# Second layer of a graph network: one shared flag for far edges, gathered products between the first two counts, copies in two halves

**Profiler page.** One profiled execution on the slowest core, in us unless ns is written; L12 is line 12 of the kernel. 1 busy time (PEld: TensorE's weight loads), 2 busy tenths in 40 slices (PEclk: granted clock), 3 DMA queues, 4 the chain that ended last, 5 costly groups with the idle time before them and its releaser, 6 DMA issues.

```text
span 2998.7 us, 83630 instructions
## 1 busy us (share of the span) xinstructions
PE 2448.5 (82%) x21481; PEld 1786.9 (60%) x21482; DVE 2822.2 (94%) x5734; ACT 2453.5 (82%) x5640; POOL 2136.2 (71%) x2200
## 2 busy tenths in 40 slices
PE   6677777777777777777777777776899999999998
PEld 5455555555555555555555555554677777777777
DVE  8899999999999999999999999998899999999998
ACT  6788888888888888888888888886777777777775
POOL 6677777777777777777777777775766666666664
PEclk9899999999999999999999999997999999999999
DMA  4232332323323323233323233232455555555553
GB/s 111 57 92 76 92 94 76 92 81 89 92 80 89 92 76 93 84 84 92 88 82 92 78 92 92 76 92 92 123 154 157 152 158 153 157 151 158 152 158 112
DMA packets 227275, 315.49 MB, mean 105 GB/s; under 512 B 115456, under 2 KB 176065, under 8 KB 214721
## 3 DMA queue, kind: packets, MB, share of 16 engines
q1 hardware_dynamic: 158370, 274.80, 28.1%
q0 software_dynamic: 68864, 40.21, 9.6%
HBM read 192.39 MB, written 122.41 MB: 105 GB/s over the span
## 4 chain that ended last, share of the span: by engine, by line
PE 40%; issue 17%; POOL 14%; DVE 13%; DMA 6%; ACT 6%; DVEq 2%; SPq 1%; ACTq 0%; POOLq 0%
POOL z_split L518 14%; PE banks L917 12%; PE banks L998 11%; PE last_bank L974 9%; DMA z_split<-table,idx 4%; DVE space_edges L1282 4%; ACT space_keys L675 3%; PE banks L891 3%; DVE space_keys L1489 2%; ACT space_nodes L765 2%; DMA idx<-in_src 2%; DVE h_split L1384 2%; DVE space_edges L1275 1%; PE banks L903 1%; DVE space_edges L1498 1%
## 5 line engine op out<-in xcount | busy, mean ns | idle before, releaser
L518 POOL DMA_INDIRECT z_split<-table,idx x1564 | 1521.5, 973 | 521.4 <-issue 478.7
L917 PE MATMUL banks<-w_sb,space_edges 128*128 128x256 f32 x3136 | 786.7, 395 | 295.6 <-DVE space_edges L1282 293.0
L917 PEld LDWEIGHTS banks<-w_sb,space_edges 128*128 128x128 f32 x3136 | 594.8, 196 | 453.5 <-ACT space_edges L651 184.0
L568 POOL DMA_INDIRECT z_split<-table,idx x588 | 575.0, 978 | 284.7 <-issue 151.7
L822 PE MATMUL win_bank<-onehot,space_keys 128*32 128x128 f32 x3128 | 377.8, 274 | 155.6 <-DVE space_keys L1314 155.4
L660 ACT ACTIVATE space_edges<-neg_iota,places 128x128 f32<-128x128 f32 x1564 | 476.5, 395 | 0.0
L822 PEld LDWEIGHTS win_bank<-onehot,space_keys 128*32 128x32 f32 x3128 | 325.6, 110 | 232.6 <-DVE acc_sb L1232 227.0
L687 ACT ACTIVATE space_nodes<-banks 128x396 bf16<-128x396 f32 x576 | 285.3, 495 | 207.5 <-PE banks L903 202.9
L1293 DVE TENSOR_REDUCE space_keys<-space_edges 128x256 f32<-128x2048 f32 x196 | 444.5, 2268 | 0.0
L998 PE MATMUL banks<-space_keys,is_part 128*128 128x396 bf16 x1788 | 390.5, 335 | 55.9 <-DVE space_keys L1489 24.9
L765 ACT ACTIVATE space_edges<-banks 128x1188 bf16<-128x1188 f32 x298 | 334.9, 1162 | 115.6 <-PE banks L998 115.3
(11 more groups left out here) (142 smaller groups left out, 3279.4 us busy)
## 6 DMA issues: line engine op xcount, KB each, us to landing
pre_table<-space_nodes SPq DMA_DIRECT2D x96, 1188.0 KB
places<-pre_table SPq DMA_DIRECT2D x288, 396.0 KB
z_split<-table,idx POOLq DMA_INDIRECT x2152
space_keys<-in_edge_t SPq DMA_DIRECT2D x196, 128.0 KB
idx<-in_src SPq DMA_DIRECT2D x196, 4.0 KB
sh<-in_sh SPq DMA_DIRECT2D x196, 16.0 KB
table<-h_split SPq DMA_DIRECT2D x5, 384.0 KB, 2.3
x_nm<-in_x SPq DMA_DIRECT2D x1, 1568.0 KB, 6.8
```

The lines of the kernel that those rows point to most:

```text
L518: pool.indirect_dma_start(out=z[j][:, t, :], out_offset=None, in_=table_dram, in_offset=bass.IndirectOffsetOnAxis(ap=idx[j][:, t:t + 1], a ...
L568: pool.indirect_dma_start(out=z_split[u][:, t, :], out_offset=None, in_=table_2, in_offset=bass.IndirectOffsetOnAxis(ap=idx[u][:, t:t + 1] ...
L917: mm = pe.matmul(w_ps[q][:, t, :], hid[q][:, t * P:(t + 1) * P], w2_sb[:, :], start=True, stop=True)
```

**Starting point.**

| what | value |
|---|---|
| time, median of 3 runs | 3000.12 us (2996.69 to 3000.52) |
| the profiled execution: its time, its span | 3000.46 us, 2998.7 us |
| busy share of the span: PE, DVE, ACT, POOL | 82%, 94%, 82%, 71% |
| PE busy in tenths, slices 28 and 29 of 40 (layers change) and after | 6 6, then 9 8 9 9 9 9 9 9 9 9 9 8 |
| mean granted clock of TensorE | 0.979 |

**Computes.**

```python
def _L1_gnn_ref(feat, eps, edge_src, edge_dst):          # feat: 12500 x 32, float32
    neigh = jax.ops.segment_sum(feat[edge_src], edge_dst, num_segments=feat.shape[0])
    return (1.0 + eps) * feat + neigh

h = jnp.maximum(_layernorm(x, axis=-1), 0.0)
x = x + _L1_gnn_ref(h, L1_gnn_eps, src, dst)
```

**Modification.** Three things in the second layer. The per-pair flag that guards the rare far edges is replaced by the maximum over all pairs, computed once in the first layer and read once by TensorE and once by VectorE. For pairs 2 and up the gathered products, their wait for the gather and VectorE's addition move from after tile 3 to after tile 0 (addition two tiles later); the counted window stays after tile 3 and its addition at the end; the one-hots for the gathered tiles are written at the end of the pair before. The copies of the stored counts view their 1,584 columns as two halves of each row (2 x 33 x 24 in place of 33 x 48).

```diff
+ONEHOTS_AT = 4
 def windows_at(i):
+    return placed_at(i) if isinstance(i, int) and i < FIRST_PRE else 0
+
+def placed_at(i):
     return len(online_tiles(i)) - 3
...
# TensorE, second_layer
-                    if k == 0:
-                        flag = pe.value_load(table[0:1, i, ANY_COL:ANY_COL + 1], min_val=0, max_val=1)
...
                     if k == windows_at(i):
                         pe.wait_ge(s_z[1][u], 16 * GATHERED * (n + 1))
                         pe.wait_ge(s_onehot[1], len(HALVES) * (i + 1))
-                        if not isinstance(i, int) or i >= 1:
+                        if isinstance(i, int) and i >= 1:
                             pe.wait_ge(s_acc[1], i)
                         if not isinstance(i, int) or i >= 3:
                             pe.wait_ge(s_counted_acc, i - 2)
-                        if not isinstance(i, int) or i >= 2:
-                            pe.wait_ge(s_counted_sb, i - 1)
                         with pe.If(flag):
                             far_sums(1, i, 0, z_split[u], 2 * i, far_flag(1, i, 0))
                             far_sums(1, i, 1, z_fallback, 2 * i + 1, far_flag(1, i, 1))
                         window_sums(1, z_split[u], onehot_2[u], GATHERED)
-                        if not isinstance(i, int) or i >= 2:
-                            counted_window(i, u)
+                    if k == placed_at(i) and (not isinstance(i, int) or i >= 2):
+                        pe.wait_ge(s_acc[1], i + 1)
+                        counted_window(i, u)
...
+            pe.wait_ge(s_any_far, 1)
+            flag = pe.value_load(any_far[0:1, 0:1], min_val=0, max_val=1)
# VectorE, columns (first layer)
+                dve.tensor_reduce(any_far[:, :], table[0:1, :, ANY_COL], AX.X, ALU.max).then_inc(s_any_far, 1)
# VectorE, pre_copy
-                dve.tensor_copy(counts[u][:, rows, 0:PRE * SPAN], pre_sb[:, rows, :]).then_inc(s_pre_copied, 1)
+                dve.tensor_copy(counts[u][:, rows, 0:PRE * SPAN].rearrange("p s (h c) -> p h s c", h=2),
+                                pre_sb[:, rows, :].rearrange("p s (h c) -> p h s c", h=2)).then_inc(s_pre_copied, 1)
# VectorE, second_layer
-                    if t < len(HALVES):
+                    if isinstance(i, int) and i == 0 and t < len(HALVES):
                         one_hot(i, u, t)
+                    if 0 <= t - ONEHOTS_AT < len(HALVES):
+                        one_hot(i + 1, 1 - u, t - ONEHOTS_AT)
...
                     if t == windows_at(i) + 2:
                         if not isinstance(i, int) or i >= 3:
                             dve.wait_ge(s_counted_acc, i - 2)
-                        if old:
-                            dve.wait_ge(s_counted_win, i - 1)
                         add_gathered(i, gathered_base)
-                        if old:
-                            dve.wait_ge(s_acc[1], i + 1)
-                            add_counted(i, counted_base)
-
-                    if t == 0:
-                        flag = dve.value_load(table[0:1, i, ANY_COL:ANY_COL + 1], min_val=0, max_val=1)
+                    if t == placed_at(i) + 2 and old:
+                        dve.wait_ge(s_acc[1], i + 1)
+                        add_counted(i, counted_base)
...
+            dve.wait_ge(s_any_far, 1)
+            flag = dve.value_load(any_far[0:1, 0:1], min_val=0, max_val=1)
```

More of the change, by code:

```diff
@@ L179, in build @@
         flags = [sb(f"flags{k}", [1, PAIRS, 2]) for k in range(2)]
+        any_far = sb("any_far", [1, 1], I32)
         fallback_flags = sb("fallback_flags", [1, PAIRS])
@@ L300, in build @@
         s_flags = sem("s_flags")
+        s_any_far = sem("s_any_far")
         s_eps = sem("s_eps")
@@ L1546, in second_layer @@
                             dve.wait_ge(s_counted_acc, i - 2)
-                        if old:
-                            dve.wait_ge(s_counted_win, i - 1)
                         add_gathered(i, gathered_base)
-                        if old:
-                            dve.wait_ge(s_acc[1], i + 1)
-                            add_counted(i, counted_base)
-                    if t == 0:
-                        flag = dve.value_load(table[0:1, i, ANY_COL:ANY_COL + 1], min_val=0, max_val=1)
+                    if t == placed_at(i) + 2 and old:
+                        dve.wait_ge(s_acc[1], i + 1)
+                        add_counted(i, counted_base)
                     if t == windows_at(i):
                         gathered_base = base_of(i, 0)
-                    if t == windows_at(i) + 1 and old:
+                    if t == placed_at(i) + 1 and old:
                         counted_base = base_of(i - 2, BASE_COL)
+            dve.wait_ge(s_any_far, 1)
+            flag = dve.value_load(any_far[0:1, 0:1], min_val=0, max_val=1)
             dve.wait_ge(s_keys, 6)
```

**Predicted.** TensorE's idle time was taken as the bound: 0.37 us times 96 pairs, 36 us, giving 2964 us at most, with GpSimd allowing about that. Most of it, 31 us, was expected: 2969 us, range 2952 to 2988 us.

**Effect.** New time over old: 0.9873, so faster.

The changed kernel takes 2962.42 us (2960.45 to 2964.05), beside 2999.23 us of the kernel before: a ratio of 0.9873, 95% interval 0.9861 to 0.9884, 36.8 us less. The profiled executions took 2960.45 and 3000.46 us.

What follows compares the result with a forecast made beforehand.

Steps and rivals of the forecast that it cites:

- TensorE's idle time: Second layer, TensorE ahead of its counts: at most 0.37 us a pair times 96 pairs, 36 us, can be won.
- the moved products: Second layer, TensorE: gathered products fill the place where it waits for ScalarE, 1.17 us between two pairs in the chain.
- cheaper copies: VectorE, ahead of the one-hots: each copy falls from 0.962 to 0.71 us, 0.75 us less for three, ending TensorE's second wait.
- GpSimd's cycle: GpSimd, per pair: six gathers 5.8 us, issue 1.5 us, about 1 us to the next pair; 8.3 to 8.4 us.
- the flag read: VectorE, once a pair: the change removes this read; no size was given.
- TensorE's waits: From 2400 to 2900 us, 21.2 us idle: more than half follows ScalarE's emptying of a bank, some VectorE's one-hots.
- The rival: Moved products wait for VectorE's window addition; 0.25 us more TensorE rest a pair gives 3024 us; chance of slower 0.07.

**Why the number came out right and the reasons did not.**

The forecast was 2969 us, in a range of 2952 to 2988; 2962.42 us came. The forecast took TensorE's idle time in the second layer as the ceiling, and expected the moved products and cheaper copies to win most of it. That the number fits is luck: the gain came from a part that it had not priced, and it stopped at GpSimd's cycle and not where TensorE's idle time ran out.

**The main cause is VectorE's read of the flag.** Taken out of each pair of the kernel before and made once, with all else left, it gave 2962.72 us in place of 2998.57: as much as the whole change. TensorE's read taken out alone gave 2998.86 beside 2999.07 us: nothing. In the kernel before, the read (line 1555) shows in VectorE's queue, from 2400 to 2900 us, by the minimum, median and maximum of each record's nanoseconds:

```profile
L1555 DVEq FUSED_REGOPS  x114: 75/132/190, 2401.3 to 2896.6; - x114
L1555 DVEq TENSOR_LOAD <-table x57: 300/309/317, 2401.4 to 2896.2; - x57
L1555 DVEq SEQ_ASSERT  x57: 23/23/33, 2402.0 to 2896.8; - x57
```

A load of 0.31 us, two register operations of 0.26 us together and a check of 0.02 us stand in the queue, 0.6 us a pair, and the next instruction of VectorE starts behind them. They counted as no busy time. What follows is the next tile's one-hots. The timeline of VectorE in the kernel before, from the place matrix ahead of the read to the one-hots behind it:

```profile
2604.99 0.27 DVE L1504 TENSOR_SCALAR place<-iota_part,column 120x128 f32<-120x128 f16 x1
2605.68 0.26 DVE L1487 TENSOR_SCALAR is_part<-iota_part,src_part 128x128 bf16<-128x128 f16 x1 [0.41 <-PE banks L998]
2605.84 0.66 DVE L1489 TENSOR_SCALAR space_keys<-iota_key,key 128x1188 bf16<-128x1188 f16 x1
```

With TensorE's read alone taken out, the gap is still there:

```profile
2600.83 0.28 DVE L1507 TENSOR_SCALAR place<-iota_part,column 120x128 f32<-120x128 f16 x1
2601.52 0.25 DVE L1490 TENSOR_SCALAR is_part<-iota_part,src_part 128x128 bf16<-128x128 f16 x1 [0.41 <-PE banks L998]
```

With VectorE's read alone taken out, it is gone:

```profile
2608.51 0.28 DVE L1507 TENSOR_SCALAR place<-iota_part,column 120x128 f32<-120x128 f16 x1
2608.70 0.25 DVE L1490 TENSOR_SCALAR is_part<-iota_part,src_part 128x128 bf16<-128x128 f16 x1
```

Over 2300 to 2860 us the mean distance from the place matrix to the one-hots was 0.61 us before and 0.20 us with VectorE's read gone, 0.41 us less; the cycle fell from 8.84 to 8.41 us, 0.43 us less. Times 96 pairs that is 41 us, and about 36 us were measured. The distance and the cycle agree because VectorE had no slack behind the gap to take it up: from 2400 to 2900 us of the kernel before it stood idle for 35.0 us, 16.5 us behind this read, 10.6 us at the end of the loop's trip and 7.9 us between its two additions.

VectorE read two more registers in every pair, the starts of the two windows:

```profile
L1520 DVEq TENSOR_LOAD <-table x114: 300/304/317, 2403.7 to 2899.8; - x114
```

In the kernel before no idle time stands behind them, for copies of 0.96 us ran meanwhile. With the copies halved to 0.56 us and nothing else changed, 8.8 us of idle time in 500 us stood behind reads of that line. So what a read costs here depends on what VectorE still has to do while it runs.

**Where the reading failed.** The prediction named the flag read without a price, and put TensorE's waits down to ScalarE and to the copies. The gap had been in sight, in a group of VectorE in the kernel before, but under another name. The same group with the one flag read once stands below it:

```profile
L1487 DVE TENSOR_SCALAR is_part<-iota_part,src_part 128x128 bf16<-128x128 f16 x339 | 89.8, 265 | 27.1 <-PE banks L998 22.1 <-issue 4.2
...
L1490 DVE TENSOR_SCALAR is_part<-iota_part,src_part 128x128 bf16<-128x128 f16 x358 | 94.5, 264 | 10.5 <-PE banks L998 10.5
```

22.1 us are put down to TensorE's counts. Of the group's 27.1 us, 16.5 us stand behind the read, 0.29 us a pair (the rest of the 0.41 us is overlap with the instruction ahead that was lost), and 10.6 us at the loop's end, which stay without the read. But the one-hots at 2605.68 us need only the buffer of the fourth tile back, the last of the pair before, whose counts had run by 2602 us. A releaser that was done more than three microseconds earlier is not the releaser; the read in the queue was. With that read alone gone, and ScalarE's work and the copies left as they were, the time fell by 36 us.

**The ceiling by TensorE's idle time.** The prediction held that no more than TensorE's idle time, 0.37 us a pair and 36 us in all, could be won. The changed kernel with five gathers a pair in place of six took 2904.47 us, 93 us below the 2997.59 us of the kernel before, with every product still issued (the sixth takes the first tile's rows again, so the sums of one gathered tile in six are left out). So the true ceiling was at least two and a half times as high. Idle time missed it because TensorE's busy time held waits too: from 2300 to 2850 us the same 124 matmuls a pair kept it busy 8.46 us in the kernel before and 7.90 us in the changed one. That the gain stopped at 36.8 us is a coincidence with another limit: GpSimd, whose cycle the prediction had put at 8.3 to 8.4 us and which the changed kernel runs at, 8.39 us with 0.3 us of waiting for TensorE in 500 us. That figure too came out by errors that cancel: for 5.8 us of gathers and 2.5 us between them, the changed kernel has 6.6 us and 1.8 us.

**The copies.** The prediction gave the three copies 0.75 us less a pair, and that to be most of the gain. They lost 0.39 us each, 1.2 us a pair (0.96 to 0.57 us), yet alone they brought 5 us (2992.40 beside 2997.59 us). By the waits GpSimd then bounded the pair, at 8.74 us: its gathers had grown from 0.97 to 1.15 us. The Trainium skill, VectorE: DVE Perf Modes, "Mode 4×_2P — both tricks at once", has four bf16 elements a cycle where both fast modes apply; by the 0.96 GHz of its "Specifications" the 1,584 elements would stream in 0.41 us, an estimate, without fixed costs. The trace's 0.56 to 0.57 us agrees in so far as it lies below the 0.83 us that two elements a cycle would take by the same estimate.

**The order.** The gathered products were to fill TensorE's wait for ScalarE. With the flag and the new order but whole-row copies the kernel took 2971.48 us, 10 us more than with the flag alone (2961.38 us), so the order by itself cost time beside the flag. A likely part of it, not tested, is that the read of the gathered window's start moved with the products, from a place beside a copy to the place that the flag's read had left. The distance from the place matrix to the one-hots is 0.48 us in that kernel, and 0.69 us in the changed kernel, more than the 0.61 us before:

```profile
2602.45 0.28 DVE L1512 TENSOR_SCALAR place<-iota_part,column 120x128 f32<-120x128 f16 x1
2603.15 0.26 DVE L1494 TENSOR_SCALAR is_part<-iota_part,src_part 128x128 bf16<-128x128 f16 x1 [0.42 <-PE banks L1003]
```

What that read costs by itself no run shows. With the flag, the new order and whole-row copies the gathers were longer too, 1.11 us beside 1.01 us with the flag alone. The order and the halved copies together changed nothing beside the flag alone (2962.42 and 2961.38 us). They did lower what TensorE and VectorE need: with five gathers a pair, the kernel with the flag alone stays at 2957.09 us and a cycle of 8.41 us, and the changed kernel falls to 2904.47 us and 7.79 us. GpSimd hides that at six gathers. So the changed kernel and the one with the flag alone come to the same time by different limits. No run has the new order and the halved copies with the flag still read in every pair: the flag's edit is shown to be enough for the gain, and not shown to be needed beside the other two.

**The rival.** The prediction's way to end slower was that the moved products wait for VectorE's addition of the previous pair's window. From 2400 to 2900 us of the changed kernel the idle time ahead of the window products' matmuls, 29.4 us, is put down to gathered rows alone; none is put down to VectorE.

**Left open:** why GpSimd's cycle is 8.74 us with the halved copies alone and 8.39 us with the whole change. The difference is in the gathers, 1.15 us beside 1.09 us, six a pair; what lengthens them is not shown.

**What to carry to other kernels.**

Price every register read in a loop on the engine that has no slack, and see what runs while it is made: here one flag, 0.6 us of queue time and no busy time, cost 0.41 us a pair and 36 us in all, while the same read on TensorE cost nothing, and two more on VectorE, beside copies of 0.96 us, left no idle time. Moving other work can put a new read into the place just cleared, as the new order did. When an idle gap is put down to an engine, check that this engine's work had not ended long before, and look up the line of the register read in the queue's own records. After the first limit goes, the next one (here GpSimd, 0.45 us a pair below) decides what the other parts of a change are worth, so time each part alone and cut the suspected limit's load to see what it hides.

**What was unexpected of the hardware.**

Gathers on GpSimd grew longer beside halved copies: from 2300 to 2860 us of the kernel with the halved copies alone, gathers that overlapped a copy by more than 0.2 us took 1.52 us on average and the others 0.97 us; in the kernel before the two were 0.98 and 0.96 us. The Trainium skill, SBUF — State Buffer, "SBUF: two separate sides", says that VectorE in a two-port mode and GpSimd hold one pair of ports in turn, each for a whole instruction; the direction agrees. It is not shown to be the cause: gathers of 1.4 to 1.6 us also stand in the kernel with the flag, the new order and whole-row copies.
